# Attention of a fused adaLN and mixture-of-experts block: value chunks and first scores at other places of the projection phase, wider evictions, and work moved off VectorE

## The edit

- The four value chunks are computed behind query chunks 6, 8, 10 and 12, not behind chunk 19. Chunks 6 to 19 and the value chunks share PSUM banks 5 to 7 in their new order.
- The scores of heads 0, 1 and 2 come behind chunks 11, 14 and 17 (before: 15, 18 and after the second value chunk). The out-projection runs one head further ahead in each chunk.
- The high and low parts of the last two query chunks (the low parts of the last four) are made in heads 0 to 3.
- The two rotation products of a chunk become one VectorE instruction of 1024 elements.
- The transposed probabilities are evicted in two parts (1024 and 256 elements) instead of three (512, 512 and 256), on both engines; the product with the values waits for them so.
- The four `normalise` instructions of the second layer norm go from VectorE to ScalarE, with two small GpSimd instructions for the shift.
- In the heads, ScalarE does all four exponentials ahead of the head's eviction, VectorE the head's low part one head later, and TensorE the extra transposes and router products behind `attend`.

```diff
+        V_AT = {6: 0, 8: 1, 10: 2, 12: 3}
+        S_AT = {11: 0, 14: 1, 17: 2}
...
-        PTB = 3
+        PTB = 2
...
-        PT_EVAC = [(3, 0, 512), (4, 512, 512), (5, 1024, 256)]
+        PT_EVAC = [(ps[:, 3:5, :].rearrange("p a b -> p (a b)"), 0, 1024), (ps[:, 5, 0:256], 1024, 256)]
+        PT_PART = (0, 0, 1, 0)
...
+            def normalise(b, i):
+
+                act.wait_ge(rstd_set, ln2_s(b) + 1)
+                act.wait_ge(shift_set, b + 1)
+                nc.scalar.activation(xn[:, i, :], xs[:, b * TT + i, :], ACT.Identity, bias=shift[:, i:i + 1],
+                                     scale=rstd[:, i:i + 1]).then_inc(xn_set, 1)
...
             def project_phase(b):
 
-                for n in range(17):
+                for n in range(NQK - 2):
                     rot_hi(b, n)
-                    if n == 13:
-                        exps(b, 0)
-                exps(b, 1)
-                values_hi(b, 0)
-                rot_hi(b, 17)
-                values_hi(b, 1)
-                rot_hi(b, 18)
-                values_hi(b, 2)
-                exps(b, 2)
-                rot_hi(b, 19)
-                values_hi(b, 3)
+                    if n + 2 in V_AT:
+                        values_hi(b, V_AT[n + 2])
+                    if n + 2 in S_AT:
+                        exps(b, S_AT[n + 2])
                 transposed_p(b, 0)
...
+                    if h + AHEAD < NH:
+                        exps(b, h + AHEAD)
+                    head_hi(b, h)
+                    if h < 2:
+                        rot_hi(b, NQK - 2 + h)
...
-                    if h + AHEAD < NH:
-                        exps(b, h + AHEAD, STRIPS[:3])
-                    head_hi(b, h)
-                    if h + AHEAD < NH:
-                        exps(b, h + AHEAD, STRIPS[3:])
+                    if b > 0 and h in (1, 2):
+                        normalise(b - 1, 2 * h - 2)
+                        normalise(b - 1, 2 * h - 1)
...
-                nc.vector.tensor_tensor(rt1[:, r, :], ps[:, chunk_bank(n), :], ropes[:, 0, :], ALU.mult)
                 if N >= RSLOTS:
                     dve.wait_ge(swapped[r], N // RSLOTS * 32)
-                nc.vector.tensor_tensor(turn[:, r, :], ps[:, chunk_bank(n), :], ropes[:, 1, :],
-                                        ALU.mult).then_inc(rope_products, 1)
+                nc.vector.tensor_tensor(rot[:, r, :, :], ps[:, chunk_bank(n), :].unsqueeze(1).to_broadcast([128, 2, S]),
+                                        ropes[:, :, :], ALU.mult).then_inc(rope_products, 1)
...
                     if h + 1 < NH:
-                        transposed_p(b, h + 1, (0, 1))
+                        transposed_p(b, h + 1, (0,))
+                    if h + AHEAD < NH:
+                        maxima(b, h + AHEAD, STRIPS[3:])
+                    if h > 0:
+                        head_lo(b, h - 1)
+                    if h + 1 < NH:
+                        transposed_p(b, h + 1, (1,))
+                    if h + AHEAD < NH:
+                        inverse(b, h + AHEAD)
+                    if h < RSLOTS:
+                        rot_lo(b, NQK - RSLOTS + h)
...
-                    head_lo(b, h)
...
             def project_phase(b):
 
                 for n in range(NKV if b > 0 else 0, NQK):
                     if b > 0:
-                        project_out(b - 1, n - NKV)
+                        for h in (0, 1) if n == NKV else (n - NKV + 1,):
+                            if h < NH:
+                                project_out(b - 1, h)
                     project(b, n)
-                    if n == 15:
-                        scores(b, 0)
-                    if n == 18:
-                        scores(b, 1)
-                project_v(b, 0)
-                project_v(b, 1)
-                scores(b, 2)
-                project_v(b, 2)
+                    if n in V_AT:
+                        project_v(b, V_AT[n])
+                    if n in S_AT:
+                        scores(b, S_AT[n])
                 transpose_p(b, 0)
-                project_v(b, 3)
```

More of the change, by code:

```diff
@@ L90, in adaln_moe_kernel @@
         ropes = sb("ropes", [128, 2, S], fp32, p1)
-        turn = sb("turn", [128, RSLOTS, S], fp32, p1)
-        rt1 = sb("rt1", [128, RSLOTS, S], fp32, p1)
+        rot = sb("rot", [128, RSLOTS, 2, S], fp32, p1)
+        rt1, turn = rot[:, :, 0, :], rot[:, :, 1, :]
         rows_a = sb("rows_a", [128, 2, D], fp32, p1)
@@ L123, in adaln_moe_kernel @@
         vare = sb("vare", [128, TT], fp32, p1)
+        nmean = sb("nmean", [128, TT], fp32, p1)
+        shift = sb("shift", [128, TT], fp32, p1)
         cst = sb("cst", [128, 2, TT], fp32, p1)
@@ L214, in adaln_moe_kernel @@
         xn_set = sem("xn_set")
+        mean_negated, shift_set = sem("mean_negated"), sem("shift_set")
         ln1_scaled, ln1_done = sem("ln1_scaled"), sem("ln1_done")
@@ L306, in ln2_n, with value_bank @@
             return min(2 * b + 2, 2 * B - 1)
+        V_AT = {6: 0, 8: 1, 10: 2, 12: 3}
+        S_AT = {11: 0, 14: 1, 17: 2}
+        UNITS = []
+        for n in range(6, NQK):
+            UNITS.append((n, None))
+            if n in V_AT:
+                UNITS.append((None, V_AT[n]))
+        Q_POS = {n: q for q, (n, m) in enumerate(UNITS) if m is None}
+        V_POS = {m: q for q, (n, m) in enumerate(UNITS) if m is not None}
         def chunk_bank(n):
-            return n % 3 if n < 6 else 5 + n % 3
+            return n % 3 if n < 6 else 5 + Q_POS[n] % 3
+        def value_bank(m):
+            return 5 + V_POS[m] % 3
         def ln1_s(b):
@@ L500, in inverse_std, with mean_shift @@
                 nc.gpsimd.tensor_tensor(rstd[:, :], vare[:, :], cst[:, 1, :], ALU.pow).then_inc(rstd_set, 1)
+            def mean_shift(b):
+                nc.gpsimd.tensor_scalar(nmean[:, :], mv[:, :, 0], -1.0, 1.0, ALU.mult, ALU.mult).then_inc(mean_negated, 1)
+                pool.wait_ge(mean_negated, b + 1)
+                pool.wait_ge(rstd_set, ln2_s(b) + 1)
+                nc.gpsimd.tensor_tensor(shift[:, :], nmean[:, :], rstd[:, :], ALU.mult).then_inc(shift_set, 1)
             def x_add(b, m):
@@ L560, in project_phase @@
                         inverse_std(ln1_s(b + 1))
-                    if n == 16:
+                    if n == 12:
                         normalise(b, 0)
[L563 to L567, removed]
+                    if n == 15:
+                        normalise(b, 1)
+                    if b > 0 and n in (17, 18):
+                        x_add(b - 1, n - 17)
                 normalise(b, 2)
@@ L577, in attention @@
                             inverse_std(ln2_s(b - 1))
+                            mean_shift(b - 1)
                         if h == 2 and b > 1:
@@ L658, in values_hi @@
                 act.wait_ge(v_product, b * TT + (m + 1))
-                nc.scalar.activation(v_hi[:, m, :], ps[:, chunk_bank(NQK + m), :], ACT.Copy,
+                nc.scalar.activation(v_hi[:, m, :], ps[:, value_bank(m), :], ACT.Copy,
                                      scale=1.0 / WSCALE).then_inc(v_hi_set, 1)
@@ L673, in transposed_p @@
             def transposed_p(b, h):
-                for n, (bank, at, w) in enumerate(PT_EVAC):
+                for n, (turned, at, w) in enumerate(PT_EVAC):
                     act.wait_ge(probs_transposed, (b * NH + h) * PTB + (n + 1))
-                    nc.scalar.activation(pt_hi[:, h % 2, at:at + w], ps[:, bank, 0:w], ACT.Copy,
+                    nc.scalar.activation(pt_hi[:, h % 2, at:at + w], turned, ACT.Copy,
                                          scale=PSCALE).then_inc(probs_t_hi, 1)
@@ L808, in modulate_first_rest @@
                                                ALU.mult, ALU.add).then_inc(ln1_done, 1)
[L810 to L815, removed]
             def modulate_last(b):
@@ L899, in values_lo @@
                 dve.wait_ge(v_hi_set, b * TT + (m + 1))
-                nc.vector.scalar_tensor_tensor(v_lo[:, m, :], ps[:, chunk_bank(NQK + m), :], 1.0 / WSCALE, v_hi[:, m, :],
+                nc.vector.scalar_tensor_tensor(v_lo[:, m, :], ps[:, value_bank(m), :], 1.0 / WSCALE, v_hi[:, m, :],
                                                ALU.mult, ALU.subtract).then_inc(v_lo_set, 1)
@@ L916, in transposed_p @@
                 for n in parts:
-                    bank, at, w = PT_EVAC[n]
+                    turned, at, w = PT_EVAC[n]
                     dve.wait_ge(probs_t_hi, (b * NH + h) * PTB + (n + 1))
-                    nc.vector.scalar_tensor_tensor(pt_lo[:, h % 2, at:at + w], ps[:, bank, 0:w], PSCALE,
+                    nc.vector.scalar_tensor_tensor(pt_lo[:, h % 2, at:at + w], turned, PSCALE,
                                                    pt_hi[:, h % 2, at:at + w], ALU.mult, ALU.subtract).then_inc(probs_t_lo, 1)
@@ L951, in project_phase @@
                             modulate_first(b + 1, n - 7)
-                    if n == 16:
-                        maxima(b, 0)
-                    if n == 18:
[L955 to L970, removed]
```

(57 more changed lines are left out.)

## The computation

```python
h = layernorm(x) * (1 + ca) + sa
q, k, v = h @ Wq.T, h @ Wk.T, h @ Wv.T        # 16 query heads, 4 key/value heads, head size 128
q, k = rope(q), rope(k)
attn = softmax(causal(q @ k.T / sqrt(128)))
x = x + ga * ((attn @ v) @ Wo.T)
h = layernorm(x) * (1 + cb) + sb
probs = softmax(h @ gate_w.T); weights, indices = top_k(probs, 2)     # 15 experts
x = x + gb * (sum over the chosen experts of weight * swiglu_e(h) + swiglu_shared(h))
```

## Baseline

| what | value |
| --- | --- |
| time, median of 3 runs | 1540.87 us (1540.72 to 1541.1) |
| the profiled execution's own time | 1543.03 us |
| its span in the profile | 1541.4 us |
| TensorE busy (matmul) | 1318.2 us, 86% |
| VectorE busy | 1318.8 us, 86% |
| ScalarE busy | 783.7 us, 51% |
| GpSimd busy | 857.4 us, 56% |
| from 474 to 618 us (one batch period of 144 us) | TensorE 133.8, VectorE 131.2, ScalarE 80.9, GpSimd 90.8 us |

### Profiler output for the unedited kernel

One profiled execution on the slowest core, in us unless ns is written; L12 is line 12 of the kernel. 1 busy time (PEld: TensorE's weight loads), 2 busy tenths in 40 slices (PEclk: granted clock), 3 DMA queues, 4 the chain that ended last, 5 costly groups with the idle time before them and its releaser, 6 DMA issues.

```text
span 1541.4 us, 29609 instructions
## 1 busy us (share of the span) xinstructions
PE 1318.2 (86%) x9791; PEld 900.5 (58%) x9791; DVE 1318.8 (86%) x3096; ACT 783.7 (51%) x2179; POOL 857.4 (56%) x1058
## 2 busy tenths in 40 slices
PE   3479998999889898989998899889998529999960
PEld 0136665666566565656665666666565418888850
DVE  5698898889988988998899889987787468999968
ACT  3147626743773476257526743773486234444430
POOL 0365457566756665576557576756675040156555
PEclk7799999999999999999999999999999859999985
DMA  6530040123003210411140033004231163244437
GB/s 229 170 76 1 19 100 22 32 76 90 29 8 101 62 32 21 103 44 32 54 96 18 32 84 83 25 5 111 52 138 30 58 192 93 82 130 125 128 102 269
DMA packets 78640, 121.32 MB, mean 79 GB/s; under 512 B 11695, under 2 KB 49714, under 8 KB 77372
## 3 DMA queue, kind: packets, MB, share of 16 engines
q1 hardware_dynamic: 66588, 96.18, 22.9%
q0 software_dynamic: 7680, 19.06, 3.7%
q10 hardware_dynamic: 4224, 4.19, 0.8%
HBM read 49.96 MB, written 29.57 MB: 52 GB/s over the span
## 4 chain that ended last, share of the span: by engine, by line
PE 37%; DVE 30%; ACT 11%; issue 11%; POOL 7%; DMA 2%; POOLq 1%; SPq 1%; DVEq 0%
PE ps L1234 10%; PE ps L1236 9%; PE ps L1235 9%; ACT pr L669 6%; PE ps L1330 5%; DVE qk_lo L895 5%; POOL results L621 5%; DVE negm L908 4%; DVE turn L890 3%; ACT pt_hi L676 3%; DVE pt_lo L919 2%; DVE rt L887 2%; ACT qk_hi L681 1%; DVE v_lo L900 1%; POOL carry L362 1%
## 5 line engine op out<-in xcount | busy, mean ns | idle before, releaser
L535 POOL TENSOR_TENSOR pr<-pr,rinv 128x512 f32<-128x512 f32 (+3 forms) x512 | 360.7, 734 | 257.0 <-DVE rinv L913 257.0
L669 ACT ACTIVATE pr<-ps,negm 128x512 f32<-128x512 f32 (+3 forms) x512 | 268.9, 540 | 111.8 <-DVE negm L908 111.5
L525 POOL TENSOR_TENSOR rt<-rt 128x512 f32<-128x512 f32 x160 | 216.4, 1360 | 188.6 <-DMA rt<-turn 188.0
L676 ACT ACTIVATE pt_hi<-ps 128x512 f16<-128x512 f32 (+1 forms) x384 | 174.8, 528 | 117.6 <-PE ps L1330 116.7
L655 ACT CAST qk_hi<-rt 128x512 f16<-128x512 f32 x160 | 98.8, 622 | 251.3 <-POOL rt L525 251.3
L919 DVE SCALAR_TENSOR_TENSOR pt_lo<-ps,pt_hi 128x512 f16<-128x512 f32 (+1 forms) x384 | 215.1, 593 | 10.2 <-ACT pt_hi L676 4.9
L908 DVE TENSOR_REDUCE negm<-ps 128x1 f32<-128x512 f32 (+3 forms) x512 | 221.8, 478 | 0.0
L1234 PE MATMUL ps<-qk_hi 128*128 128x512 f16 (+3 forms) x512 | 155.2, 303 | 48.4 <-ACT pr L669 43.8
L1330 PE MATMUL ps<-ident,pr 128*128 128x128 f32 x1280 | 163.5, 274 | 18.3 <-DVE pt_lo L919 13.8
L895 DVE TENSOR_TENSOR qk_lo<-rt,qk_hi 128x512 f16<-128x512 f32 x160 | 144.7, 904 | 26.6 <-ACT qk_hi L655 26.6
L1330 PEld LDWEIGHTS ps<-ident,pr 128*128 128x128 f32 x1280 | 139.3, 141 | 27.6 <-issue 15.3
(11 more groups left out here) (196 smaller groups left out, 3166.9 us busy)
## 6 DMA issues: line engine op xcount, KB each, us to landing
rt<-turn SPq DMA_DIRECT2D x320, 128.0 KB, 2.3
xt<-expert_in SPq DMA_DIRECT2D x80, 130.0 KB, 2.1
yk<-results SPq DMA_DIRECT2D x16, 512.0 KB, 6.5
stage<-w_t SPq DMA_DIRECT2D x4, 1408.0 KB
expert_in<-hm_b SPq DMA_DIRECT2D x8, 512.0 KB, 5.3
xt<-expert_in SPq DMA_DIRECT2D x32, 128.0 KB, 2.1
out<-yo ACTq DMA_DIRECT2D x8, 512.0 KB, 5.3
xs<-x SPq DMA_DIRECT2D x1, 3584.0 KB, 13.0
```

What stands on the lines that cost most here:

```text
L525: nc.gpsimd.tensor_tensor(rt1[:, r, :], rt1[:, r, :], rt2[:, r, :], ALU.subtract).then_inc(qk_rotated, 1)
L535: last = nc.gpsimd.tensor_tensor(p, p, rinv[:, slot, i:i + 1].to_broadcast([128, w]), ALU.mult)
L669: nc.scalar.activation(pr[:, slot, P_AT[i]:P_AT[i] + w], ps[:, bank, col:col + w], ACT.Exp, bias=negm[:, slot, i:i + 1], accum_out=rsum[:, ...
L676: nc.scalar.activation(pt_hi[:, h % 2, at:at + w], ps[:, bank, 0:w], ACT.Copy, scale=PSCALE).then_inc(probs_t_hi, 1)
```

## Forecast, written ahead of the run

VectorE's chain was taken to bound the projection phase, ScalarE's loop the heads. Terms of about 1, 3, 2.5 and 1 us were summed as 7 us a batch; 8 batches, less a margin, gave 50 us: 1491 us, range 1458 to 1523.

## Measured

Change in run time: +4.4%.

The changed kernel takes 1607.97 us (median of 4 runs, 1604.85 to 1611.19) where the kernel before takes 1540.8 us: a ratio of 1.0437, 95% interval [1.0416, 1.0459]. It is slower by 67 us; the forecast was 1491 us, 50 us faster. Its profiled span is 1609.6 us.

The account below looks back on a forecast made before the run.

Parts of the forecast that it names:

- the heads gain little: Heads: the loop through ScalarE sets the pace, so only 0.1 to 0.2 us for some eight heads, 1 us a batch.
- ScalarE's loop: Heads: transposed-tile eviction 1.36 us, three exponentials 1.63, head's eviction 0.49, fourth exponential, then TensorE; about 5.15 us per head.
- VectorE's 7.4 us of waits for the head's eviction: Heads: VectorE's idle time, counted as slack to take the last four low parts from the projection phase.
- the 0.49 us of the head's eviction: Heads: ScalarE's loop sheds this, and gives back about 0.4 us because the 1024-wide eviction begins after eight transposes.
- way to the other side: Heads: waiting for the wide eviction adds 0.5 us each, 52 us in all; 1553 us if projection gains 40; slower 0.09.
- VectorE is nearly always on the chain of waits: Projection phase: VectorE was taken to bound it, with the chain leaving VectorE only at the phase's end.
- the merged product: Projection phase: one 1024-wide VectorE instruction for each pair saves 0.07 us times 16 on the chain, about 1 us a batch.
- the low parts moved into the heads: Projection phase: the last four low parts, 0.93 us each, leave for heads where VectorE had slack; about 3 us a batch.
- the tail: Projection phase's end: head 2's exponentials, a high and a low part delay the first transposes; earlier scores and values save 2.5 us.

## Review

### Why the prediction was wrong

**The main cause: one instruction behind a wait in VectorE's queue.** In the changed kernel VectorE makes the low part of a head one head later, behind the eviction of the next head's transposed probabilities. TensorE needs that low part before it may overwrite the head's PSUM bank with the extra row transposes or the router's products. So TensorE waits for VectorE, VectorE for ScalarE's eviction, ScalarE for TensorE's transposes: a circle of 6.7 us where such a head took 5.0 to 6.1 us. TensorE's waits for that low part come to 75 us, of which about 8 us stood there before under another name, and the kernel lost 67. With the low part moved ahead of the eviction, still one head late, the kernel took 1561 us and not 1608; with the low part back in its own head 1575 us. The step of the prediction that failed is "the heads gain little": it took ScalarE's loop for what sets the pace in the heads and VectorE's 7.4 us of waits for the head's eviction for slack, forecast 1 us less per batch in the heads, and put the head's low part, made later, at nothing. The heads became 8 to 10 us longer in most batches. The prediction never asked which TensorE instruction waits for this low part, though the kernel shows it: the extra transposes carry the wait `head_lo_set >= b * NH + h`.

**The second part: the wide eviction.** The forecast saw that one eviction of 1024 elements begins after eight transposes and not four, priced it at 0.4 us on ScalarE alone, and set against it the 0.49 us of the head's eviction that moves behind the exponentials. On the path it is paid more than once: VectorE cannot start its low part until ScalarE's 1024 are done, and the banks come free together. With three parts put back alone the kernel took 1569 us, heads without extra work 4.8 us for 5.2, heads with row transposes 5.9 for 6.7. The prediction's way to the other side, 0.5 us in every head from this wait and 1553 us in all, was near the mark in the size of this one effect (0.4 us) for plain heads, but it knew nothing of the circle that made most of the loss. Against before, plain heads lost only 0.1 to 0.2 us, as the rest of the new order gained most of what the eviction cost: 4.8 us with three parts, for 5.0 before. The two effects sit in one circle, so what each gives back when undone alone (47 and about 40 us) adds up to more than the loss.

**The step that failed for the projection phase** was "VectorE is nearly always on the chain of waits", from which it drew 6.5 us a batch (1 for the merged product, 3 for the low parts moved into the heads, 2.5 for the tail). With the 1 us of the heads that makes 7.5 us, where the prediction wrote 7; the slip changes nothing. The chain followed VectorE, but TensorE had no gap there either. TensorE's busy time of the kernel before in that phase (stretch; length, then busy us of PE, PEld, DVE, ACT and POOL, the granted clock, DMA):

```profile
475.00:500.00 25.00, 25.00 (x177) 17.10 (x175) 24.23 (x44) 5.90 (x10) 16.17 (x14) 1.00 0.47 115
500.00:524.00 24.00, 23.54 (x160) 14.67 (x158) 23.06 (x37) 6.83 (x16) 12.91 (x12) 1.00 0.41 95
```

A busy matmul row can hide gaps, so the spacing has to be read too: it was full. Six matmuls of 512 columns at 0.216 us and twelve of 256 at 0.109 us make 2.60 us, and one chunk followed the next after 2.61 us (502.63 to 505.24). The Trainium skill, "TensorE: Matmul & The Clock Gate", Back-to-back issue gap, gives N / 2.4 + 2.5 ns at the full clock for the gap of a single matmul, 216 ns for 512 columns, and says that a stream of weight loads and matmuls sustains about 131 ns. The trace, a stream of such pairs, has 0.215 to 0.217 us at a granted clock of 1.00: it agrees with the formula and not with the 131 ns. So a batch could win only TensorE's idle time at the end of the phase, 4.7 us before, and the new order has 4.4 us of its own: 1.6 for value low parts, 2.8 for the residual (VectorE's product that empties the banks of the out-projection, which the first transposes reuse); the value chunks had covered it before. With all orders in the heads undone and the new projection phase kept, the kernel took 1542 us: nothing gained. The low parts moved into heads where "VectorE had slack" were not free there either: the heads of that run take 1 us more in each batch but the first. In the first batch, with no out-projection in the phase, TensorE did wait for VectorE, and that batch did gain, 7 us. Moving the residual forward as well did not help (1542.5 us); it exchanged one wait for another.

**TensorE's clock** takes part in the loss, and how much is open. In the kernel before, its granted clock was 1.00 from 120 to 1180 us. In the changed kernel it fell to 0.50, the level of 1.2 GHz of its two (1.2 and 2.4), twelve times between 310 and 1240 us, for 3 to 8 us each: at each of the seven waits of 3.4 us ahead of the counting products, and at five of the seven waits of 2.8 us for the residual. The shortfall from 1.00, summed over these stretches, is 24 us of full-speed time; an estimate from it is that the clock cost at most some 24 of the 67 us. The same sum is 14 us with the low part back in its own head, 15 with it ahead of the eviction, 22 with three parts and 3 with all orders in the heads undone. The falls come with the waits, so they look like a consequence of the new orders and not like a cause beside them, but no run parts the two. With all orders in the heads undone the clock fell at two of the seven waits for the residual; the stretches from the last head to the next batch's first took 66.4 and 64.2 us there, and 63.7 to 64.2 in the other five. With the residual moved forward as well the clock stayed at 1.00 from 120 to 1184 us, and the time was the same.

**The merged rotation product** was sized rightly on VectorE: 1.22 us and 1.14 to the next, where the pair took 1.20. Alone in the kernel before it saved 4.6 us of the 11 us that 0.07 us for 160 chunks would be. Why that part and not more was not settled: VectorE and TensorE are both near full in the phase, and it would fit that only the chunks where VectorE comes last pay, which is argued and not shown.

**What the runs leave open.** No run undid both the low part's place and the wide eviction with the rest of the heads' new order kept, and none put back alone the place of TensorE's extra transposes and router products, now behind the product with the values. So how much of the last 20 us behind the 1561 us belongs to the head's later eviction on ScalarE, seen as 7.0 to 7.6 us in the router's heads, how much to the wide eviction and how much to the clock, is argued from timelines and not shown.

### What to carry to other kernels

Before an instruction is moved later in an engine's queue, look up every wait on its semaphore on the other engines, and check that nothing now ahead of it waits, through whatever engines, for the one that waits for it: here 44 us less work on VectorE did not repay a circle closed in six of a batch's sixteen heads. Where the chain of waits names one engine, compare the spacing of the other engine's instructions with what they need back to back; if that too is full, only its gaps can be won. And before an eviction that feeds a second engine is widened, price the wait for the whole of it: here a wider one saved 0.07 us of VectorE's time and cost 0.4 us a head in the pipeline between the engines.

### What the runs showed of the hardware

- Two VectorE instructions of 512 elements from PSUM (the rotation products of the kernel before) start 0.60 us apart, and one of 1024 in the changed kernel holds the engine for 1.13 to 1.14 us; the fixed part saved by merging is 0.07 us.
- ScalarE's eviction of 1024 elements took 1.02 us and one of 512 0.60 us, but instructions overlap: 1024 and 256 together took 1.30 us, 512, 512 and 256 took 1.36. Widening saved ScalarE 0.06 us.
- TensorE's granted clock had a mean of 0.79 from 557 to 562 us in the changed kernel, behind a wait of 2.83 us that ended at 555.85, and the ten transposes behind that wait took 2.37 us, for 1.26 us at a granted clock of 1.00.
